# Second layer in equal slots of 456 columns, with the negated lower value evacuated by ScalarE

**Profile.** How to read it: one execution, slowest core, us unless ns; L and a number is a source line. 1 busy time by engine, 2 the same in 40 slices (tenths; PEclk the granted TensorE clock), 3 DMA queues, 4 the chain that set the end, 5 groups by cost and what they waited for, 6 DMA issues and landing times. The chain is left out here.

```text
span 10702.6 us, 203457 instructions
## 1 busy us (share of the span) xinstructions
PE 9893.9 (92%) x68912; PEld 4593.8 (43%) x68912; DVE 9124.0 (85%) x8728; ACT 6208.5 (58%) x6368; POOL 1489.5 (14%) x1275
## 2 busy tenths in 40 slices
PE   6999989899899998998983999999999999999999
PEld 3544444444444444444441434433433334334434
DVE  7878878788787787886864999999999999999998
ACT  2433333343333343333330888888888888888888
POOL 0000000000000000000000223332333233323333
PEclk9999999999999999999996999999999999999999
DMA  3235455455454554554446344444444444444443
GB/s 100 71 95 160 136 140 154 124 159 158 124 152 132 143 164 118 162 151 116 130 127 222 103 113 111 111 109 112 111 111 113 113 111 111 110 112 111 112 112 103
DMA packets 749845, 1344.83 MB, mean 126 GB/s; under 512 B 112696, under 2 KB 180664, under 8 KB 749008
## 3 DMA queue, kind: packets, MB, share of 16 engines
q1 hardware_dynamic: 747280, 1335.30, 46.0%
q10 hardware_dynamic: 1792, 0.01, 0.0%
q0 software_dynamic: 64, 0.07, 0.0%
HBM read 830.40 MB, written 504.57 MB: 125 GB/s over the span
## 5 line engine op out<-in xcount | busy, mean ns | idle before, releaser
L1184 DVE SCALAR_TENSOR_TENSOR acc<-pbuf,dwc,acc 128x1024 f32<-128x1024 f32 x3072 | 3716.6, 1278 | 742.5 <-ACT acc L638 738.7
L776 PE MATMUL ps<-t0b,w 64*64 64x512 f32 x9472 | 2224.5, 595 | 359.0 <-DVE zb L1362 155.3
L776 PE MATMUL ps<-zb,w 64*64 64x512 f32 x9472 | 2214.0, 592 | 0.0
L776 PE MATMUL ps<-zb,w3h 64*64 64x512 f32 x9472 | 2208.0, 595 | 0.0
L776 PE MATMUL ps<-t2b,w3t 64*64 64x512 f32 x9472 | 2196.9, 592 | 0.0
L1369 DVE SCALAR_TENSOR_TENSOR zb<-t1b,cur,zb 128x1536 f32<-128x1536 f32 (+1 forms) x888 | 1716.7, 1933 | 0.2 <-ACT t1b L717 0.2
L1362 DVE SCALAR_TENSOR_TENSOR zb<-xr,cur,ps 128x1536 f32<-128x1536 f32 (+1 forms) x888 | 1448.2, 1631 | 263.7 <-PE ps L776 249.9
L725 ACT ACTIVATE t2b<-ps,cur 128x1536 f32<-128x1536 f32 (+1 forms) x888 | 1241.5, 1398 | 628.0 <-PE ps L776 617.4
L708 ACT ACTIVATE t0b<-xr,cur 128x1536 f32<-128x1536 f32 (+1 forms) x888 | 1344.5, 1514 | 72.4 <-POOL w3t L529 72.4
L776 PEld LDWEIGHTS ps<-t0b,w 64*64 64x64 f32 x9472 | 726.1, 132 | 1526.8 <-issue 1483.3
L717 ACT ACTIVATE t1b<-zb,cur 128x1536 f32<-128x1536 f32 (+1 forms) x888 | 1263.9, 1423 | 8.9 <-DVE zb L1362 8.9
(11 more groups left out here) (164 smaller groups left out, 10450.1 us busy)
## 6 DMA issues: line engine op xcount, KB each, us to landing
xr<-x_scratch SPq DMA_DIRECT2D x592, 384.0 KB, 5.1
x_scratch<-yxa SPq DMA_DIRECT2D x224, 768.0 KB, 4.9
x_scratch<-yxb SPq DMA_DIRECT2D x224, 384.0 KB, 6.6
xd<-x_scratch SPq DMA_DIRECT2D x888, 96.0 KB
xr<-x_scratch SPq DMA_DIRECT2D x296, 256.0 KB, 3.8
sxa<-in_x_dram SPq DMA_DIRECT2D x128, 512.0 KB, 5.1
v_scratch<-acc SPq DMA_DIRECT2D x512, 128.0 KB, 2.5
yxa<-in_x_dram SPq DMA_DIRECT2D x128, 512.0 KB, 6.1
```

Of the source, the lines that this page charges most:

```text
L776: return nc.tensor.matmul(o, l, r, start=start, stop=stop, **kw)
L1184: nc.vector.scalar_tensor_tensor(out=a, in0=pbuf[:, s, t, dy:dy + RB, dx:dx + W], scalar=dwc[:, t, tap:tap + 1], in1=a, op0=ALU.mult, op1= ...
```

**Starting point.**

| engine | busy in the span | busy from 6000 to 7000 us |
|---|---|---|
| TensorE (PE) | 9893.9 us, 92% | 946.44 us |
| VectorE (DVE) | 9124.0 us, 85% | 942.59 us |
| ScalarE (ACT) | 6208.5 us, 58% | 862.02 us |
| GpSimd (POOL) | 1489.5 us, 14% | 306.27 us |
| DMA, share of 16 engines | 46.0% | 0.43 |

**Task.**

```python
# layer 0: x + proj(attention(depthwise3x3(qkv(group_norm(x)))))
x = x + L0(_gn(x), ...)
# layer 1, for every channel c; ms are 1x3, 3x3, 3x3, 3x1 matrices
def _logits_cumulative(logits):
    for i in range(4):
        logits = einsum('cof,cfn->con', softplus(ms[i]), logits) + bs[i]
        if i < 3:
            logits = logits + tanh(fs[i]) * tanh(logits)
    return logits
lower = _logits_cumulative(xq - 0.5)      # xq = _gn(x)
upper = _logits_cumulative(xq + 0.5)
sign = -sign(lower + upper)
likelihood = abs(sigmoid(sign * upper) - sigmoid(sign * lower))
x = x + maximum(likelihood, 1e-6)
```

**Modification.** All six bodies of a group have three slots of 456 pixels; the last slot of a row half has 440. The two scratches now hold a row's left and right half instead of even and odd blocks, and the first layer stores three copies of a full block of 1024 in one transfer where it used two. The last body of a group is loaded and stored in other pieces, and its short slot takes stale columns through the arithmetic, which are not stored. nl, the negated lower value, is computed by ScalarE out of PSUM with a bias negated in the tables, and no longer by VectorE.

```diff
-SLOTS = (3, 3, 3, 3, 2, 2)
-NIT = len(SLOTS)
-TW = 3 * HALF
-REG = 6 * HALF
+NIT = 6
+SW = 456
+LASTW = NPX // 2 - 17 * SW
+TW = 3 * SW
+REG = NIT * SW
+XFERS = [4] * (NIT - 1) + [6]
...
             def x1_store(...):
-                for h in range(2):
-                    sp.dma_start(x1_rep[h][at(ra, CA), :, c],
-                                 oa[:, s, h * HALF:h * HALF + HALF].unsqueeze(1).broadcast_to([CA, 3, HALF])).then_inc(x1_stored[s], 16)
+                sp.dma_start(x1_rep[half][at(ra, CA), :, at(col[0], BLK)],
+                             oa[:, s, :].unsqueeze(1).broadcast_to([CA, 3, BLK])).then_inc(x1_stored[s], 16)
...
             def load_xr(row, it):
+                    if it < NIT - 1:
+                        src = bass.AP(x1_dram[h].tensor, off, [[HPX, 64], [REG, 3], [1, SW]])
+                        sp.dma_start(xr[p, it % 3, :], src).then_inc(xr_loaded[it % 3], 16)
+                    else:
+                        src = bass.AP(x1_dram[h].tensor, off, [[HPX, 64], [REG, 2], [1, SW]])
...
+                        src = bass.AP(x1_dram[h].tensor, start_of(row * (3 * HPX) + (it * SW + 2 * REG)), [[HPX, 64], [1, LASTW]])
...
 # ScalarE
+            def fin_nl(m, gp):
+                act.wait_ge(c_done, m * 2 + 1)
+                ge(act, hl_done, m)
+                nc.scalar.activation(nl[:, :], ps[:, PC, 0:SW], ACT.Identity, scale=-1.0, bias=cur[:, gp, K_N3:K_N3 + 1]).then_inc(nl_done, 1)
...
                     t2(n - 1, 0, w1_)
+                if w2_ is not None:
+                    fin_nl(n - 2, w2_)
                 if w is not None:
                     t1(n, 0, par, w)
...
 # TensorE
                 def stage_a(side, i):
-                    gp, ch = w
-                    if i < ch:
-                        for r in range(2):
-                            last = mm(ps[64 * r:64 * r + 64, PA + i, :], w1[64 * r:64 * r + 64, gp, :],
-                                      t0b[64 * r:64 * r + 64, side, i * HALF:i * HALF + HALF])
+                    gp = w
+                    for r in range(2):
+                        last = mm(ps[64 * r:64 * r + 64, PA + i, 0:SW], w1[64 * r:64 * r + 64, gp, :],
+                                  t0b[64 * r:64 * r + 64, side, i * SW:i * SW + SW])
...
 # VectorE
-            def fin_nl(m, w):
-                dve.wait_ge(c_done, m * 2 + 1)
-                ge(dve, hl_done, m)
-                nc.vector.tensor_scalar(nl[:, :], ps[:, PC, :], cur[:, w[0], K_C3:K_C3 + 1], -1.0, ALU.add, ALU.mult).then_inc(nl_done, 1)
```

More of the change, by code:

```diff
@@ L44 @@
 LASTROW = ROWS - G
-SLOTS = (3, 3, 3, 3, 2, 2)
-NIT = len(SLOTS)
-STORES = [4 if ch == 3 else 8 for ch in SLOTS]
-STORED_BY = [16 * sum(STORES[i % 2:i:2]) for i in range(NIT)]
-STORED = 16 * sum(STORES[0::2])
-TW = 3 * HALF
-REG = 6 * HALF
+NIT = 6
[4 more added lines that the diff above has]
+XFERS = [4] * (NIT - 1) + [6]
+XFER_BY = [16 * sum(XFERS[i % 2:i:2]) for i in range(NIT)]
+XFER = [16 * sum(XFERS[0::2]), 16 * sum(XFERS[1::2])]
 HPX = NPX // 2
 NIN = 41
-NC_ = 19
+NC_ = 20
 HB = NBLK // 2
@@ L144, in build @@
         xr = sb1("xr", [GP, 3, TW])
-        xd = sb1("xd", [GP, 2, HALF])
+        xd = sb1("xd", [GP, 2, SW])
         t0b = sb1("t0b", [GP, 2, TW])
@@ L149, in build @@
         zb = sb1("zb", [GP, 2, 2, TW])
[L150 to L158, removed]
+        nl = sb1("nl", [GP, SW])
+        hl = sb1("hl", [GP, 2, 2, SW])
+        neq = sb1("neq", [GP, 2, SW])
+        sig = sb1("sig", [GP, 2, SW])
+        dif = sb1("dif", [GP, SW])
+        lik = sb1("lik", [GP, SW])
+        res = sb1("res", [GP, 2, SW])
+        K_S0, K_O0, K_W1, K_A1, K_C1, K_C2, K_C3, K_F1, K_MF, K_M2, K_MM, K_N3 = 0, 1, 3, 6, 7, 9, 11, 13, 14, 15, 18, 19
         def c1set(s):
@@ L231, in groups, with xr_count, slots @@
             group(NG - 1, 1)
+        def xr_count(gi, it):
+            return gi * (96 if it % 3 == 2 else 64) + (32 if it < 3 else 96 if it == NIT - 1 else 64)
         def place(gi, gp, it):
             if it < 0:
-                return None if isinstance(gi, int) and gi == 0 else (1 - gp, SLOTS[it + NIT])
+                return None if isinstance(gi, int) and gi == 0 else 1 - gp
             if it >= NIT:
-                return None if isinstance(gi, int) and gi == NG - 1 else (1 - gp, SLOTS[it - NIT])
-            return gp, SLOTS[it]
+                return None if isinstance(gi, int) and gi == NG - 1 else 1 - gp
+            return gp
         def bodies(gi):
             return range(NIT + 6 if isinstance(gi, int) and gi == NG - 1 else NIT)
-        def slots(ap, ch):
-            return ap[:, 0:ch * HALF].rearrange("p (a n) -> p a n", n=HALF)
+        def slots(ap):
+            return ap.rearrange("p (a n) -> p a n", n=SW)
         @block.sync
@@ L313, in proj_load, with x1_store @@
                                  ).then_inc(v_loaded[s], 16)
-            def x1_store(b, ra, rb, j, s, oa=yxa, ob=yxb):
+            def x1_store(b, ra, rb, j, s, half, oa=yxa, ob=yxb):
+                col = [(2 * j + s) * BLK + (h * HALF - half * HPX) for h in range(2)]
+                col = [c if isinstance(c, int) else sp.snap(c) for c in col]
                 sp.wait_ge(ya_done, b * NBLK + j * 2 + (s + 1))
-                c = at((2 * j + s) * HALF if isinstance(j, int) else sp.snap(j * (2 * HALF) + s * HALF), HALF)
-                for h in range(2):
-                    sp.dma_start(x1_rep[h][at(ra, CA), :, c],
-                                 oa[:, s, h * HALF:h * HALF + HALF].unsqueeze(1).broadcast_to([CA, 3, HALF])).then_inc(x1_stored[s], 16)
+                sp.dma_start(x1_rep[half][at(ra, CA), :, at(col[0], BLK)],
+                             oa[:, s, :].unsqueeze(1).broadcast_to([CA, 3, BLK])).then_inc(x1_stored[s], 16)
                 sp.wait_ge(yb_done, b * NBLK + j * 2 + (s + 1))
                 for h in range(2):
-                    sp.dma_start(x1_rep[h][at(rb, CB), :, c],
+                    sp.dma_start(x1_rep[half][at(rb, CB), :, at(col[h], HALF)],
                                  ob[h * CB:h * CB + CB, s, :].unsqueeze(1).broadcast_to([CB, 3, HALF])).then_inc(x1_stored[s], 16)
@@ L346, in x1_complete @@
             def x1_complete(b):
-                taken, stored = b * NBLK + NBLK, b * (64 * HB) + 64 * HB
+                taken, stored = b * NBLK + NBLK, b * (48 * HB) + 48 * HB
                 if not isinstance(b, int):
@@ L358, in image, with turn @@
                 pa, pb = row_of(b, -C), row_of(b, CA - C)
-                def turn(j, s, jp, sp_, last=False):
+                def turn(j, s, jp, sp_, half=0, last=False):
                     if not (isinstance(j, int) and j == 0):
@@ L371, in turn @@
                         if has_y:
-                            x1_store(b - 1, pa, pb, jp, sp_)
+                            x1_store(b - 1, pa, pb, jp, sp_, half)
+                M = HB // 2
                 turn(0, 0, None, None)
                 turn(0, 1, 0, 0)
-                with sp.Fori(1, HB - 1) as j:
+                with sp.Fori(1, M) as j:
                     turn(j, 0, j - 1, 1)
                     turn(j, 1, j, 0)
-                turn(HB - 1, 0, HB - 2, 1)
-                turn(HB - 1, 1, HB - 1, 0, True)
+                turn(M, 0, M - 1, 1)
+                turn(M, 1, M, 0, 1)
+                with sp.Fori(M + 1, HB - 1) as j:
+                    turn(j, 0, j - 1, 1, 1)
+                    turn(j, 1, j, 0, 1)
+                turn(HB - 1, 0, HB - 2, 1, 1)
+                turn(HB - 1, 1, HB - 1, 0, 1, True)
                 if has_y:
-                    x1_store(b - 1, pa, pb, HB - 1, 1)
+                    x1_store(b - 1, pa, pb, HB - 1, 1, 1)
                     x1_complete(b - 1)
@@ L393, in _ @@
             proj_load(NB - 1, ra, rb, 0, 1, True)
[L394 to L397, removed]
+            M = HB // 2
+            for half, j0, j1 in ((0, 1, M + 1), (1, M + 1, HB)):
+                with sp.Fori(j0, j1) as j:
+                    for s in range(2):
+                        proj_load(NB - 1, ra, rb, j, s, True)
+                        x1_store(NB - 1, ra, rb, j - 1, s, half, sxa, sxb)
             for s in range(2):
-                x1_store(NB - 1, ra, rb, HB - 1, s, sxa, sxb)
+                x1_store(NB - 1, ra, rb, HB - 1, s, 1, sxa, sxb)
             x1_complete(NB - 1)
@@ L413, in _, with start_of @@
             sp.wait_ge(l1_zeroed, 5)
+            def start_of(off):
+                return off if isinstance(off, int) else sp.snap(off)
             def load_xr(row, it):
-                ch, s = SLOTS[it], it % 3
-                off = row * (3 * HPX) + it * HALF
-                off = off if isinstance(off, int) else sp.snap(off)
+                off = start_of(row * (3 * HPX) + it * SW)
                 for h in range(2):
-                    src = bass.AP(x1_dram[h].tensor, off, [[HPX, 64], [REG, ch], [1, HALF]])
-                    sp.dma_start(xr[64 * h:64 * h + 64, s, 0:ch * HALF], src).then_inc(xr_loaded[s], 16)
```

(150 more changed lines are left out.)

19 lines of the change are left out of this document (4 added, 15 removed).

**Outcome.** Run time went down by 1.7%.

The kernel with the change took 10520.07 us (median of four runs, 10513.84 to 10525.68), beside 10704.49 us for the kernel before in the same comparison: a ratio of 0.9828, with a 95% interval of 0.9811 to 0.9845. That is 184 us faster, where 330 us had been forecast, and 30 us above the upper end of the stated range.

The account below looks back on a forecast made before the run. Three engines at 9.2 to 9.7 us a body, interlocking imperfectly, were taken to give 10.0 to 10.1 us in the second layer. (10.81 - 10.06) x 444 = 333 us saved gave 10375 us, range 10265 to 10490.

Parts of the forecast that it names:

- three-slot bodies of 11.09 us: Second layer before the change: three-slot bodies are set by VectorE, 11.09 us each, with no idle between its z1 operations.
- the six final steps: VectorE, second layer: as wide for two slots as for three, they get narrower; 4 x 0.17 and 4 x 0.06 us deducted.
- z1 at 1368 columns: VectorE's z1 operation in the new three-slot bodies: about 1.63 us, from 1.04 ns a column.
- a block of six matmul pairs: TensorE: 2.57 us before, 2.29 at 456 columns; four blocks make 9.2 us a body.
- VectorE's work: VectorE's need per second-layer body after the change: 9.5 us, from 11.09 less nl and narrower final steps.
- 10.06: Second-layer body time after the change, taken as 10.0 to 10.1 us because three engines will not interlock perfectly.
- so 9.7: ScalarE's load per body after the change: busy 9.3 us before, with nl adding about 0.55.
- credited VectorE with 0.66 us less: VectorE: nl, 0.66 us in every body, leaves.
- 3.8 us of work in 4.27: Short half, z1 to z1: at least 4.27 us through stage A, where VectorE itself needs only 3.8.
- its strongest way to the other side: nl in ScalarE's order delays t1 and t2, all bodies keep 11.09 us: 124 us more, 10830 us; slower, chance 0.05.
- The loop that it did sum up: z1 to z1 through stage A: short half 1.63 + 2.29 + some 0.35, 4.27 us; long half 5.7.
- The first layer's wider stores: First layer: three wider stores in place of four are off its path and change little.

**Why the prediction was wrong.**

**Main cause of the measured 184 us.** The equal slots gain and the move of nl takes nearly half of it back. With nl put back on VectorE and the slots of 456 kept, the kernel took 10371.1 us, 331 us less than the kernel before; the whole change took 10520.07. With the old slots and nl moved alone it took 10739.44 us, 38 more than before. So the gain is the slots', and the move costs 149 us on top of them. It costs because in ScalarE's program nl stands between t2 and t1 of side 0, ahead of the next t0, and a closed loop runs through it (t0, stages A and B on TensorE, t2, nl, t1, sig, t0). That loop was 10.25 us long, the measured period of most bodies. Without nl's 0.52 it is 9.73, and most bodies then took 9.72.

**The slots: the sizes were right.** The prediction had VectorE's three-slot bodies of 11.09 us and the six final steps, as wide for two slots as for three, as what equal slots would improve. z1 at 1368 columns was put at 1.63 us and took 1.633; a block of six matmul pairs at 2.29, and took 2.31 and 2.30. VectorE's work was put at 9.5 us a body, and it was busy for 9.55. Why equal slots gain rests on these sizes; no run tested narrower final steps or the lost two-slot bodies by themselves. That the slots alone gave 331 us, nearly the 330 forecast for both edits, is chance: their steady bodies took 9.72 us where 10.06 had been forecast, and long ones, spoken of below, brought their mean back to 10.08.

**The move of nl: the step that failed.** The prediction counted nl as load on ScalarE: 9.3 us a body and about 0.55 for nl, "so 9.7". That lay under the 10.06 us that it took for a body, so nl was free there; and it credited VectorE with 0.66 us less. (The two terms add up to 9.85; nothing in the prediction says what came off. Measured were 9.64.) The size of nl was right (0.52 us from start to start, 0.63 as a duration), the use of it wrong. ScalarE is not full: in a steady body it still waits 0.60 us for TensorE. What matters is what stands behind nl in ScalarE's order. And the credit on VectorE was worth next to nothing: nl stood in its short half, from z1 of side 0 to z1 of side 1, where the prediction itself had 3.8 us of work in 4.27. With nl back there this half took 4.40 us, as it did without nl; in a body where it took 4.49, VectorE waited 0.17 us in place of 0.68, and that body took 9.77 us in place of 10.25. The prediction had named nl in ScalarE's order as its strongest way to the other side, with an 11.09 us body; the mechanism was that one, at 10.25 us, and it should have been in the sum.

**The loop that it did sum up: a little short, and not the bound.** This is VectorE's, from z1 to z1 through stage A. The prediction took 4.27 and 5.7 us, 9.97; measured were 4.40 and 5.84, 10.24. But with GpSimd's two operations cut to 16 columns, h1 fell from 2090 to 1638 ns on average, VectorE's wait grew by 318 us in 4000, and the time stayed at 10530.43 us. So this loop had no part in the 10.25.

**A test from the other side.** With ScalarE's next t0 moved ahead of the second sig, and the same operations on every engine, the kernel took 10353.33 us, 167 less than the whole change. The loop loses sig's 0.47 us, to 9.78, and steady bodies took 9.7 to 9.9. ScalarE's load was the same, so its load wasn't what held the body at 10.25. The swap also took dif and lik out of h1's way (1638 ns on average), which by itself had gained nothing. The page "Perfetto Trace Analysis" of the Trainium skill, in the section "Optimizing Scalar/DVE Operations", says that with VectorE saturated, moving some work to ScalarE may make sense. Before the change VectorE was busy for 94% and ScalarE for 86% of the stretch from 6000 to 10000 us, and the measurement goes against the move: it lost 38 us alone and 149 us together with the slots.

**The time of a mean body.** The steady 10.25 us aren't all: 385 bodies in 4000 us are 10.39 each. From 7000 to 7400 us two bodies of every six take 10.31 and 10.34 us, and one in twelve, where the loop over two groups begins anew, 11.0 to 13.1 us. The prediction had no term for that: it took its steady 10.06 us from the mean of 10.81, which contains such long bodies too (11.3 and 11.8 us in the same stretch of the kernel before). Of the 10.39 - 10.06 = 0.33 us that it was short, 0.19 lie in the steady bodies and 0.14 in these. By the count of bodies, nl costs 10.39 - 10.08 = 0.31 us and not the 0.52 of the steady ones, as with nl on VectorE the one body in twelve is longer, 13.8 to 14.6 us in the same stretch.

**The rest.** The first layer's wider stores changed nothing, as forecast: the second layer's first matmul moved by 0.4 us.

**What to carry to other kernels.**

Moving an operation from a busy engine to a less busy one is not priced by the two loads: write down the operations that stand behind it in the new engine's order, follow the chain from there through the other engines and back, and add the operation's start-to-start time to that loop. Where several loops are nearly equal in a trace, the waits don't tell cause from follower; shorten one and see whether the period moves. When two edits come together, run each alone: here one gained 331 us and the other lost.

**What the runs showed of the hardware that was not expected.**

h1 reads two operands from SBUF, and its time depends on where GpSimd's two operations fall: 1.63 us apart from them, 2.56 beside them in the kernel with the change, 2.00 in a body with nl back on VectorE. lik itself takes 2387 ns in the change and 1165 where t0 was moved, at the same 456 columns. The three final steps, with one operand in PSUM, take 0.68 to 0.69 us in all three. The page "SBUF — State Buffer" of the Trainium skill, in the section "Who interferes with whom", says that a VectorE instruction with two SBUF inputs contends with a GpSimd instruction that reads SBUF, and that one with at most one, outside its two-port modes, does not; these rows agree. It cost VectorE up to 0.9 us a body and nothing of the kernel's time, as another loop set the period.

At the turn of the loop over two groups TensorE waits for up to 2.3 us in the change and 4.0 us with nl on VectorE, for nothing that the profile shows:

```profile
PE ps L805 <- issue: 48.5, 24, 2.3
```

```profile
PE ps L799 <- issue: 98.6, 32, 4.0
```

No run tested what it waits for there; the cause stays open.
